# Self-attention of a decoder layer: the copy of each step's weighted values out of PSUM is moved from ScalarE to VectorE

## What was changed

`store` leaves ScalarE's list, where it stood between the first unit of exponentials and the third rounding, and enters VectorE's, between the second and the third subtraction of a step. The semaphores stay: it waits for `weighed` and raises `attn_stored`.

```diff
         @block.scalar
...
-            def store(n):
-                if n < 0:
-                    return
-                act.wait_ge(weighed, n + 1)
-                act.copy(attn_t[:, n // PAIRS, n % PAIRS, :], o_ps[:]).then_inc(attn_stored, 1)
-
...
             for n in range(-2, STEPS):
                 round_turned(n, 4)
                 round_turned(n + 1, 0)
                 round_turned(n + 1, 1)
                 exponents(n + 2, 0)
-                store(n)
                 round_turned(n + 1, 2)
...
         @block.vector
...
+            def store(n):
+                if n < 0:
+                    return
+                dve.wait_ge(weighed, n + 1)
+                dve.tensor_copy(attn_t[:, n // PAIRS, n % PAIRS, :], o_ps[:]).then_inc(attn_stored, 1)
+
             for n in range(-3, STEPS):
                 maxima(n + 2, 1)
                 rest_of_turned(n + 1, 1)
+                store(n)
                 rest_of_turned(n + 1, 2)
```

## The program it belongs to

```python
# x: (4, 512, 256), 16 heads of 16 channels
q, k, v = heads(xn @ Wq.T + bq), heads(xn @ Wk.T + bk), heads(xn @ Wv.T + bv)
attn = einsum('bhnd,bhmd->bhnm', q, k) * scale
attn = attn + rel[None]                       # interpolated bias of each head
attn = where(triu(ones, k=1), -inf, attn)     # causal
attn = softmax(attn, axis=-1)
out = einsum('bhnm,bhmd->bhnd', attn, v)
x = x + out @ Wo.T + bo
```

## Baseline

| what | value |
| --- | --- |
| median of 3 runs | 2714.42 us (2713.26 to 2716.15) |
| profiled execution, its own time | 2713.35 us |
| span of the profiled execution | 2711.5 us |
| mean granted TensorE clock | 0.979 |
| busy share of the span: TensorE, VectorE, ScalarE | 95%, 72%, 59% |
| first and last start of the copy to `attn_t` | 120.1 and 334.6 us, 32 copies |

### Its profile

One profiled execution on the slowest core, in us unless ns is written; L12 is line 12 of the kernel. 1 busy time (PEld: TensorE's weight loads), 2 busy tenths in 40 slices (PEclk: granted clock), 3 DMA queues, 4 the chain that ended last, 5 costly groups with the idle time before them and its releaser, 6 DMA issues. The chain is left out here.

```text
span 2711.5 us, 47093 instructions
## 1 busy us (share of the span) xinstructions
PE 2578.7 (95%) x17664; PEld 2320.1 (86%) x17664; DVE 1965.6 (72%) x3680; ACT 1590.0 (59%) x3005; POOL 133.2 (5%) x149
## 2 busy tenths in 40 slices
PE   6699969999999999999999999999999999999976
PEld 4699867998899889998999899988998899889965
DVE  5688886777777677777777677767776777677766
ACT  3599824666466646564666566656564655566554
POOL 0352030000000000000000000000000000000003
PEclk9799978999999999999999999999999999999988
DMA  4896333001200020003000300030003000200000
GB/s 169 237 190 145 81 129 124 24 16 42 84 17 23 27 99 17 23 9 117 17 16 16 115 18 16 16 110 24 16 16 109 24 16 16 100 28 16 8 13 32
DMA packets 89710, 156.99 MB, mean 58 GB/s; under 512 B 42720, under 2 KB 56416, under 8 KB 88000
## 3 DMA queue, kind: packets, MB, share of 16 engines
q1 hardware_dynamic: 85008, 141.66, 17.1%
q0 software_dynamic: 3200, 12.59, 1.5%
q10 hardware_dynamic: 1328, 0.39, 0.1%
HBM read 123.02 MB, written 27.39 MB: 55 GB/s over the span
## 5 line engine op out<-in xcount | busy, mean ns | idle before, releaser
L1297 ACT CAST pt_hi<-xt_ps 128x512 fp32r<-128x512 f32 x1024 | 592.5, 585 | 574.8 <-PE xt_ps L1267 558.8
L1363 DVE TENSOR_TENSOR pt_lo<-xt_ps,pt_hi 128x512 fp32r<-128x512 f32 x1024 | 704.5, 688 | 265.4 <-ACT pt_hi L1297 262.1
L1352 DVE TENSOR_SCALAR_CACHE_REDUCE xprobs<-xs_ps 128x1024 f32<-128x1024 f32 x512 | 626.5, 1224 | 175.5 <-PE xs_ps L1216 170.2
L1278 PE MATMUL xo_ps<-pt_hi,v_hi 128*128 128x256 f32 x2048 | 649.5, 317 | 1.3 <-DVE pt_lo L1363 1.3
L1303 ACT ACTIVATE xprobs<-xprobs,xneg_max 128x1024 f32<-128x1024 f32 x512 | 591.5, 1155 | 26.7 <-DVE xneg_max L1358 26.7
L1267 PE MATMUL xt_ps<-ident,xprobs 128*128 128x128 f32 x4096 | 604.2, 272 | 0.0
L1278 PE MATMUL xo_ps<-pt_lo,v_hi 128*128 128x256 f32 x2048 | 577.6, 282 | 0.0
L1278 PE MATMUL xo_ps<-pt_hi,v_lo 128*128 128x256 f32 x2048 | 576.0, 281 | 0.0
L1267 PEld LDWEIGHTS xt_ps<-ident,xprobs 128*128 128x128 f32 x4096 | 485.0, 140 | 60.7 <-issue 6.9
L1278 PEld LDWEIGHTS xo_ps<-pt_hi,v_hi 128*128 128x128 f32 x2048 | 388.8, 190 | 4.0 <-DVE pt_lo L1363 1.3
L1278 PEld LDWEIGHTS xo_ps<-pt_lo,v_hi 128*128 128x128 f32 x2048 | 389.4, 190 | 1.9
(11 more groups left out here) (203 smaller groups left out, 2809.0 us busy)
## 6 DMA issues: line engine op xcount, KB each, us to landing
blocks<-ctx_split SPq DMA_DIRECT2D x68, 768.0 KB, 5.8
xq<-x_split SPq DMA_DIRECT2D x64, 512.0 KB, 3.3
q_st<-rel_split SPq DMA_DIRECT2D x32, 256.0 KB, 4.7
q_st<-q_split SPq DMA_DIRECT2D x32, 192.0 KB, 4.6
k_st<-k_split SPq DMA_DIRECT2D x32, 192.0 KB, 5.2
ctx_split<-ctx_out POOLq DMA_DIRECT2D x8, 768.0 KB, 4.8
q_split<-stage_hi SPq DMA_DIRECT2D x4, 1024.0 KB, 9.4
k_split<-stage_hi SPq DMA_DIRECT2D x4, 1024.0 KB, 10.8
```

Source lines behind the costliest of these rows:

```text
L1278: last = pe.matmul(o_ps[:, 0:GQ], v[:, vs], pt[:, c % 3, GQ * j:GQ * (j + 1)], start=c == 0 and j == 0 and m == 0, stop=c == PIECES - 1 an ...
L1297: act.copy(pt_hi[:, c % 3, :], t_ps[:, c % 3, :]).then_inc(t_rounded, 1)
L1352: dve.tensor_scalar(probs[:, par if kind == "A" else 1 - par, t, CHUNK * i:CHUNK * (i + 1)], s_ps[:, buf, :], LOGIT, None, ALU.mult, ALU.m ...
L1363: dve.tensor_tensor(pt_lo[:, c % 3, :], t_ps[:, c % 3, :], pt_hi[:, c % 3, :].bitcast(F32), ALU.subtract).then_inc(t_ready, 1)
```

## Forecast, written ahead of the run

The prediction took TensorE to pace self-attention at 7.03 us a step; a loop of 7.66 us, less some overlap, gave 0.62 us more over 31 meetings, or 19 us, hence 2733.5 us, range 2725 to 2742.

## Measured

Change in run time: +0.82%.

The changed kernel takes 2737.78 us (median of 6, 2735.43 to 2739.04) against 2714.51 us (median of 6, 2712.42 to 2716.15): 23.3 us slower, a ratio of 1.0082 with a 95% interval of 1.0072 to 1.0092. The profiled execution took 2735.43 us, with a span of 2733.6 us, 22.1 us more than before.

The account below looks back on a forecast made before the run.

Parts of the forecast that it names:

- TensorE paces the stage: In the 32 self-attention steps, TensorE was said to set the pace at 7.03 us a step, its list hardly pausing.
- ScalarE's copy held up nothing: Before the change, ScalarE's copy was said to end 0.44 us before the weigh that needs the free bank.
- the time freed on ScalarE: 0.59 us a step plus a 0.27 us wait taken off ScalarE, claimed to be off the path.
- a wait of some 0.65 us: At a step's first weigh, due at 234.44: bank free at about 235.1 instead of 234.00, so TensorE waits.
- the loop of scores, VectorE's list, copy, matmul, scores: First weigh to scores, VectorE's maxima and list, subtraction, copy: 2.82 + 0.03 + 3.53 + 0.68 + 0.6 = 7.66 us against 7.03.
- The mis-sized term: The copy on VectorE, estimated at 0.6 to 0.7 us and entered in the loop's sum at 0.6.
- an overlap of back-to-back subtractions: On VectorE, a little overlap was allowed for, making the added length 0.55 to 0.7 us a step, taken as 0.62.
- The pair that it looked at: VectorE's two subtractions beginning at 233.79, taking 1.42 us together; the copy could not begin before the first ended, about 234.47.
- The way to the other side: Not slower if VectorE's 19.3 us idle absorbed the copy and ScalarE's 0.27 us reached TensorE: 2706 us; faster given 0.03.

## Looking back

### Why the prediction came out nearly right, and what it sized too small

The main cause: there is one PSUM bank for the weighted values, and the copy that frees it was put behind maxima and a subtraction in VectorE's list, so it ended too late for TensorE, and each step became 0.70 us longer on average. In the trace of the changed kernel the last matmul into the bank ended at 237.75 us, the copy ran from 238.97 to 239.65, and the next step's first matmul into the bank started at 239.70 after 0.65 us of idle time. Before, ScalarE's copy began as soon as the bank was full and ended 0.44 us ahead of need. Over 31 such meetings this is 21.8 us, of a difference of 23.3 us between the medians.

That the place is the cause and not the work was shown by three kernels. The kernel before, run beside them, took 2715.56 us. With the copy moved ahead of that one subtraction, VectorE doing exactly the same work, the kernel took 2722.78 us in place of 2737.78. With the copy left on ScalarE and a copy of the same size added to VectorE, which nobody waits for, it took 2719.29 us. With the copy on ScalarE and merely put behind one more rounding, it took 2731.3 us.

Point by point:

- That TensorE paces the stage, and that ScalarE's copy held up nothing, was right: in the kernel before TensorE was busy 215.4 of the 220 us from 120 to 340, and no matmul of the stage waited for the copy.
- That the time freed on ScalarE is worth nothing agrees with the traces: its wait for transposes grew from 8.3 us (140 to 330 us) to 42.1 us (140 to 350 us).
- That a wait of some 0.65 us would arise at the first matmul of a step, and that a loop carries it on from step to step, was right: the wait was 0.65 us in the trace, and the loop of scores, VectorE's list, copy, matmul, scores is 7.73 us long and was forecast at 7.66.
- The mis-sized term was the copy. In the loop's sum the subtraction ahead of it stood with 0.68 us and the copy with 0.6. Measured, the copy started 0.60 us after the subtraction, and TensorE went on 0.73 us after the copy's start. That the sum came so near is in part luck, since the two errors go opposite ways.
- The prediction then allowed for an overlap of back-to-back subtractions and set the cost at 0.62 us a step, 19 us; it measured 0.70. The pair that it looked at shows no overlap, with 1.42 us for two of 0.684, since the second of them waited for its rounding. Elsewhere the overlap is real for VectorE's own next instruction, which starts 0.59 or 0.60 us after one of 0.68. It does nothing for TensorE, which waits for the copy's signal.
- A term was left out: the stage ends on VectorE's list, and two reductions which used to be done before the last copy had ended now stand behind it, 1.3 us. With the step at 0.70 us and this term in, the sum is 31 x 0.70 + 1.3 = 23.0 us.
- The way to the other side was that VectorE's idle time would take in the copy, by starting the list of each step earlier. The idle time before the subtractions did go, from 18.5 us to nothing, but it could not bring the copy forward. In the step of the kernel before it lay behind the copy's new place, ahead of the fourth subtraction:

```profile
229.44 0.69 DVE L674 TENSOR_TENSOR spt_lo<-t_ps,spt_hi 128x512 fp32r<-128x512 f32 x1 [0.66 <-ACT spt_hi L631]
```

The maxima that follow it waited for TensorE's scores even then, and started 0.03 us behind them. In the changed kernel VectorE's idle time, 30.6 us in 27 steps, stands ahead of these maxima, and so waits for TensorE, which waits for VectorE's copy.

The Trainium skill, "PSUM — Partial Sum Buffer", section "Engine vs sequencer instructions", says that the queues of ScalarE and VectorE are strict FIFO. The traces agree: the copy's bank was full at 237.75 us and VectorE did not take the copy before the maxima and the subtraction listed ahead of it, at 238.97.

The Trainium skill, "Perfetto Trace Analysis", section "Optimization Strategy", says that a gap which repeats on the engine that should be saturated can mean too little SBUF or PSUM for the next tile. The trace agrees: the wait for the one bank came in all 31 steps that reuse it. A second bank was not tried, so that it would help is not shown.

### What to carry to other kernels

When work is moved between engines, find the buffer that it frees and lay the time at which the new engine's list comes to it against the time at which the buffer is next needed; spare time of the engine, as an average, says nothing of this: VectorE was busy 72% of the span here. If the release falls late, follow it round: when the waiting engine also feeds that engine, the lateness returns in every step, and the step's new length is the sum round that loop. In that sum a waiter on another engine counts a full instruction and its signal (here 0.73 us), and an instruction's successor on the same engine only the distance from start to start (here 0.59 or 0.60 us).

### What the runs showed of the hardware

The same copy of 128x512 fp32 from PSUM to SBUF took 678 ns on VectorE and 587 ns on ScalarE. The next instruction on the engine started after 0.59 us on VectorE (238.97 to 239.56) and after 0.49 us on ScalarE (233.41 to 233.90 before the change), while TensorE, waiting for the copy, started 0.05 us after its recorded end (239.65 to 239.70).

The Trainium skill, "VectorE: DVE Perf Modes", in its section on the TRN2 errata, gives, from PSUM to SBUF, 120 cycles at 0.96 GHz for VectorE and 172 cycles at 1.2 GHz for ScalarE, each plus the elements of a partition over a factor of the performance mode. With that factor at 1, 512 elements are an estimate of 658 and 570 ns; the traces' 678 and 587 ns agree within 3%.

A wait recorded on the weight loads is not the same amount of lost matmul time: with one of 0.24 us gone, the matmuls on its two sides came 0.16 us closer (1.05 to 0.89 us).
